# Moving the output projection, the router's steps and a placing of queries within the pipeline of a relative-position attention

**Trace summary.** How to read it: one execution, slowest core, us unless ns; L and a number is a source line. 1 busy time by engine, 2 the same in 40 slices (tenths; PEclk the granted TensorE clock), 3 DMA queues, 4 the chain that set the end, 5 groups by cost and what they waited for, 6 DMA issues and landing times. The chain is left out here.

```text
span 961.9 us, 23013 instructions
## 1 busy us (share of the span) xinstructions
PE 759.5 (79%) x8699; PEld 537.4 (56%) x8699; DVE 573.0 (60%) x1364; ACT 438.0 (46%) x1114; POOL 347.8 (36%) x430
## 2 busy tenths in 40 slices
PE   2789989798998989898229999926987888788835
PEld 1567767576776767686227777713544444444423
DVE  1599574656565575677623233325566878877676
ACT  2345655364554546364013232224775755654511
POOL 2151515142241515103640000044787775554610
PEclk9999999898997989799559999955899988997875
DMA  7414200010010001001155233014222202200000
GB/s 225 130 15 173 30 8 16 8 18 8 13 12 6 16 7 18 7 8 24 50 158 113 74 105 117 17 42 138 81 78 72 74 22 67 72 7 6 7 6 11
DMA packets 95714, 49.60 MB, mean 52 GB/s; under 512 B 59289, under 2 KB 89113, under 8 KB 94889
## 3 DMA queue, kind: packets, MB, share of 16 engines
q1 hardware_dynamic: 87120, 38.76, 15.7%
q10 hardware_dynamic: 6448, 5.26, 1.7%
q0 software_dynamic: 2048, 4.20, 1.5%
HBM read 34.53 MB, written 13.66 MB: 50 GB/s over the span
## 5 line engine op out<-in xcount | busy, mean ns | idle before, releaser
L737 ACT ACTIVATE probs<-bank,negmax 128x256 f32<-128x256 f32 x256 | 119.0, 473 | 85.9 <-DVE negmax L826 83.0
L563 PE MATMUL bank<-VT,pT 128*32 128x128 f32 (+1 forms) x4096 | 130.8, 271 | 3.8 <-DVE om L834 3.8
L1930 DVE TENSOR_REDUCE L_negmax<-bank 128x2 f32<-128x512 f32 x128 | 87.9, 691 | 64.8 <-PE bank L1525 61.9
L744 ACT ACTIVATE pT<-bank 128x512 f32<-128x512 f32 x128 | 76.5, 598 | 96.9 <-PE bank L537 96.3
L563 PEld LDWEIGHTS bank<-VT,pT 128*32 128x32 f32 x4096 | 102.3, 114 | 27.8 <-issue 26.0
L826 DVE TENSOR_REDUCE negmax<-bank 128x2 f32<-128x512 f32 x128 | 87.6, 684 | 35.0 <-PE bank L527 34.6
L1722 POOL TENSOR_TENSOR L_pT_masked<-L_pT,causal 128x512 f32<-128x512 f32 x64 | 84.1, 1316 | 44.6 <-ACT L_pT L1842 44.5
L521 PE MATMUL bank<-keys,Qc 64*128 64x256 f32 x512 | 79.1, 431 | 14.6 <-DVE Qr L406 8.6
L537 PE MATMUL bank<-ident,probs 128*128 128x128 f32 x512 | 83.8, 289 | 3.7 <-ACT pT L744 3.7
L527 PE MATMUL bank<-EK,Qr 128*128 128x160 f32 (+2 forms) x512 | 85.8, 314 | 0.0
L527 PEld LDWEIGHTS bank<-EK,Qr 128*128 128x128 f32 x512 | 72.0, 205 | 23.4 <-issue 23.4
(11 more groups left out here) (239 smaller groups left out, 1332.3 us busy)
## 6 DMA issues: line engine op xcount, KB each, us to landing
Q<-qk_parts_dram SPq DMA_DIRECT2D x15, 288.0 KB
K<-qk_parts_dram SPq DMA_DIRECT2D x45, 96.0 KB
G<-mod_rows_dram SPq DMA_DIRECT2D x2, 2048.0 KB, 10.4
W_sb<-in_W12T SPq DMA_DIRECT2D x8, 512.0 KB, 4.5
qk_parts_dram<-qk_parts SPq DMA_DIRECT2D x8, 384.0 KB, 2.8
expert_in<-zeros SPq DMA_DIRECT2D x8, 320.0 KB, 3.5
xe<-expert_in SPq DMA_DIRECT2D x8, 320.0 KB, 3.2
expert_out<-ye ACTq DMA_DIRECT2D x8, 320.0 KB, 5.4
```

The costliest lines, as they stand in the source:

```text
L563: mm = pe.matmul(out, pT[:, u % 2, jj, c, rows], vals, start=(n == 0), stop=(n == 1), skip_group_check=True)
L737: a = act.activation(probs[:, u % 4, jj, :], S_bank[u % 4][:, jj * S:(jj + 1) * S], ACT.Exp, bias=negmax[:, u % 4, jj:jj + 1], accum_out=s ...
L744: act.activation(pT[:, u % 2, :, :, :], PT_bank[:].rearrange("p (j c n) -> p j c n", j=2, c=2), ACT.Identity).then_inc(pT_ready, 1)
L1930: dve.tensor_reduce(negmax[:, i // MG % 2, :, i % MG], S_bank[i % NS][:].rearrange("p (c n) -> p c n", c=TB), AX.X, ALU.max, negate=True). ...
```

**Timings so far.**

| what | value |
|---|---|
| time, median of 3 runs | 965.53 us (965.4 to 967.96) |
| the profiled execution's own time | 963.7 us |
| its span in the profile | 961.9 us |
| busy share of TensorE / VectorE / ScalarE / GpSimd | 79% / 60% / 46% / 36% |
| mean granted clock of TensorE | 0.879 |

**Reference program.**

```python
# first attention (16 heads of 8), per batch; h = layernorm(x) * (1 + ca) + sa
q, k, v = (proj(W, b) for W, b in ((Wq, bq), (Wk, bk), (Wv, bv)))
logits = einsum('bhqd,bhkd->bhqk', q, k) + einsum('bhqd,qkd->bhqk', q, rk)   # rk, rv: embK[idx], embV[idx]
w = softmax(logits)
out = einsum('bhqk,bhkd->bhqd', w, v) + einsum('bhqk,qkd->bhqd', w, rv)
x = x + ga * (out.reshape(..., 128) @ Wo.T + bo)
# what the router and the experts read
h = layernorm(x) * (1 + cb) + sb
xn = layernorm(h) * ln_gamma + ln_beta
logits = xn @ Wr.T            # softmax, top 2 of 8 experts follow
```

**Modification.** The output projection stands at steps 8 and 9 instead of 9 and 10, and the third projection (values and queries by token) at 6 instead of 5. The router's two moments stand at 10 and 11 instead of 11 and 12. Its second scaling on VectorE stands at 13 instead of 14, while its transposes on TensorE and their copy on ScalarE stay at 14; the logits stay at 15. On GpSimd the two powers of the router stand between the two placings of queries instead of behind both.

```diff
-        PROJECT_AT = (3, 4, 5)
-        FINISH_AT = (9, 10)
-        ROUTE_AT = (11, 12, 14, 15)
+        PROJECT_AT = (3, 4, 6)
+        FINISH_AT = (8, 9)
+        ROUTE_AT = (10, 11, 13, 15)
+        TURN_ROUTE_AT = 14
...
         # tensor
-                    if not first and k in ROUTE_AT:
-                        route(b - 1, ROUTE_AT.index(k))
+                    if not first and k in (TURN_ROUTE_AT, ROUTE_AT[3]):
+                        route(b - 1, 2 if k == TURN_ROUTE_AT else 3)
...
         # gpsimd
                 if not last:
                     far_keys(b + 1, 1 - par)
                     spread_queries(b + 1, 0)
-                    for s in range(2):
-                        place_queries(b + 1, 1 - par, s)
+                    place_queries(b + 1, 1 - par, 0)
                 if not first:
                     power(r_var, 2 * (b - 1), rvar, rrstd, r_rstd)
                     power(r_var, 2 * (b - 1) + 1, rvar, rrstd, r_rstd)
                 if not last:
+                    place_queries(b + 1, 1 - par, 1)
                     far_values(b + 1, 1 - par)
...
         # scalar
-                    if not first and k == ROUTE_AT[2]:
+                    if not first and k == TURN_ROUTE_AT:
                         route(b - 1)
```

**Estimate beforehand.** TensorE was taken to set the pace in the first attention (32 to 480 us). Savings of 22 + 9 + 17 = 48 us at most, less about 10, gave 38 us: 928 us, 912 to 950 in 8 of 10 cases.

**Effect.** Faster: a run takes 2.4% less time than it did.

| kernel | time, median (runs) |
|---|---|
| before | 965.46 us (960.45 to 967.96, 4 runs) |
| changed | 940.35 us (938.01 to 944.58, 4 runs) |

The ratio is 0.9761, with a 95% interval of 0.9724 to 0.9799: 25 us faster, in the range of 912 to 950 and 12 us short of the 928 that was forecast. The profiled execution of the changed kernel took 940.3 us, its span is 938.4 us, and the mean granted clock rose from 0.879 to 0.898.

A forecast was written before the change was run, and what follows sets the result against it.

The forecast's parts named there:

- While VectorE needs about 14 us, TensorE has about 14.7: Between output projection and router's transposes: TensorE's own work covers VectorE's chain, so the wait vanishes or shrinks below 1 us.
- Router's waits: TensorE's waits for the router's normalised rows inside the batches, seven of about 3.2 us: 22 us to be saved.
- Third projection: TensorE's seven waits of the third projection for ScalarE in the first attention: 9 us at most to be saved.
- Taken back by new waits: New short waits, with VectorE nearly as late as TensorE, and the last batch together take back about 10 us.
- Clock: Slow matmuls behind each router wait regain clock: 2.5 us for each of seven batches, 17 us.
- The third projection finds ScalarE done: 9 us at most.: Placed a step later, the third projection no longer waits for ScalarE in the first attention: at most 9 us saved.
- 2.5 us of clock for each of seven, 17 us.: Low clock behind the router's waits: 4 of 11 us lost in one batch, 2.5 us counted for each of seven.
- The last batch should take back: In the last batch the router's choice shares VectorE; with new short waits this takes back about 10 us.
- The route to a slower kernel: Second placing, behind the second power, ends near 236; next batch's scores wait and the clock falls: 970 us, slower chance 0.04.

The follow-up runs named there:

- the kernel with the placings out of the way: Changed kernel with both placings of queries ahead of both powers and the third projection at step 5, both as before the change: 933.76 us, ratio 0.9709.

**Why the prediction was right, and where its size was off.**

**The main cause.** The kernel became 25 us faster because TensorE got more work of its own ahead of the router's transposes. VectorE's chain from the output projection to the router's normalised rows starts one step sooner, so that TensorE has 14.3 us of own work behind the output projection where it had 10.3, and the scaling, a step ahead of its transposes, keeps VectorE's instructions in between the same. TensorE's wait for the rows fell from 3.20 us in each batch to 1.35 in most, and to nothing in the last. With only these steps new, and the third projection and the placings of queries as before the change, the kernel took 933.76 us, against 963.37 for the kernel before measured beside it. With output projection and moments alone put back to their old steps it took 975.06 us, 35 more than the changed kernel's 940.35, and the wait was 4.92 us. A part of those 35 us is not the step's: placings of queries on GpSimd then held VectorE up by 3.1 us in each of six batches, in the changed kernel by 2.5. The scaling's step by itself is worth about 1.3 us in a batch (in the last batch, where nothing is placed, a wait of 1.96 us instead of 3.25). The clock goes with the waits: in one batch the 6.7 us behind the wait of 3.20 us ran at a granted clock of 0.50, those behind 1.35 us at 1.00, and over six batches 14.0 of the 21.9 us gained are TensorE's shorter busy time for the same matmuls. With waits of 4.92 us the clock over these batches was 0.91, before the change 0.92, after it 0.97. That the steps carry the gain was forecast, and holds.

**"While VectorE needs about 14 us, TensorE has about 14.7": the step that failed.** TensorE took 15.3 us, 14.3 of its own work and 1.0 of a new wait for VectorE's product `om`. VectorE took 16.6. In it the second scaling took 2.31 us instead of 0.60, and the multiplication by the gate 1.23 instead of 0.43, each held until a placing of queries on GpSimd (3.71 us) ended. The forecast looked at the moved placing only for its reader, the next batch's scores, which it reached in time: it ended at 227.9, and they began at 232.2. It did not ask what VectorE does meanwhile. Where the instruction lies beside the placing decides, as four kernels show:

| third projection | powers between the placings | powers behind both |
|---|---|---|
| at step 6 | 940.35 us (scaling 2.31, gate 1.23) | 947.23 us (residual's addition 3.70 instead of 0.43, gate 1.21) |
| at step 5 | 938.36 us (scaling 2.31, gate 0.43) | 933.76 us (gate 1.09, scaling 0.59) |

In the last one the wait at the transposes is gone from nearly all batches. The Trainium skill states this mechanism, on the page "SBUF — State Buffer", section "SBUF: two separate sides": GpSimd and VectorE share a port pair by an exclusive lock, which a VectorE instruction needs in a two-port mode or, against a GpSimd instruction that reads SBUF, with two inputs from SBUF, and whichever comes second stands still until the first is over. The traces agree: the instructions held are SBUF to SBUF and end within 0.8 us behind the placing, while the product read from PSUM (`om`) took its usual 0.34 us beside one.

**The sum, term by term.** Router's waits, 22 us forecast: 32.3 fell to 21.4, so 10.9. This term was mis-sized. Inside the batches 9.8 us of waiting were left (1.4 in the kernel with the placings out of the way), and the wait behind the last batch grew from 9.6 to 11.6. Third projection, 9 us forecast: 9.1. Taken back by new waits, about 10 forecast: 12.3. Clock, 17 us forecast: 14.0. That makes 22 us where 38 were forecast, and the profiled span fell by 23.5.

**"The third projection finds ScalarE done: 9 us at most."** The wait of 1.32 us went, but one of 0.70 us for the copy of the turned probabilities came in its place, and the later placing held up the multiplication by the gate. With this move alone taken back the kernel took 938.36 us: beside the rest of the change it is worth nothing measurable. Where both placings run ahead of the powers it even costs 13 us (933.76 and 947.23 us).

**"2.5 us of clock for each of seven, 17 us."** From the first batch's transposes to the last's, TensorE's busy time for the same matmuls fell by 14.0 us and its idle time by 7.9. So this term came near, and the clock, not the waits, was the larger part of the gain. The forecast took 4 us lost from 11 us at a mean clock of 0.63, a little high: of these 11 us TensorE was idle for 3.2, and the low clock of 0.50 over the other 6.73 us behind the wait costs 3.4 us and not 4. The gain is spread unevenly: of the first four batches measured in this way, those without the loop's jump went from clocks of 0.97 and 0.91 to 1.00, those with it only from 0.93 and 0.89 to 0.94.

**What the forecast did not count: the jump of the loop.** Behind it TensorE waits for no data; the trace marks it "issue". This wait grew from 2.87 to 4.15 us at one jump and from 2.23 to 3.73 at the other, as the first scores behind the jump come about 6 us after the transposes in either kernel (6.6 and 6.2 before, 6.4 and 5.9 after), and the clock is low behind them: 0.71 and 0.70 in the next 10 us. Why the scores come at that time is not shown. With the loop written out the changed kernel took 924.04 us and the kernel before 954.32 us: the loop costs 16 us after the change and about 9 before it, the latter with a spread of the runs of 12 us. The Trainium skill, "Runtime: NRT & Kernel Launch", section "Instruction fetch mechanics", says that a taken branch to a place outside the fetched pages stalls until its page is fetched. That the waits vanish with the jump agrees; that TensorE waits for its page no run here shows, as the packets of the instruction queue do not tell their engine and stand also where there is no such wait.

**"The last batch should take back" part of the gain** was wrong in sign: between its transposes and those of the batch before it gained the most but for one, 51.5 us to 46.7. GpSimd places no queries there, and its transposes do not wait at all.

**The shortfall of 12 us** (940 against 928): the kernel with the placings out of the way was 6.6 us faster, so about half of it is VectorE held up by GpSimd. The jump of the loop may be the rest, as the change is worth about 30 us instead of 25 with the loop written out, but these 5 us are not clear of the spread of the runs (4 to 12 us). The route to a slower kernel, scores waiting for late queries, did not occur.

**What to carry to other kernels.**

When work is moved in a schedule, list for the moved instruction both its readers and what runs beside it at that moment, on VectorE for a GpSimd instruction and the other way round; a GpSimd pass over SBUF can stretch a 0.4 us VectorE instruction to its own end. Two moves that each look neutral or bad alone may be good together, as they place the same long instruction. Removing a wait ahead of a loop's jump gives less than elsewhere, since the jump's own wait may take some of it back (here 1.2 and 2.7 us gained in the batches with a jump, 3.6 and 5.9 in their neighbours): read the gain batch by batch.

**What the runs showed of the hardware.**

- A two-input or scaling instruction of VectorE between SBUF operands was held up while a 3.7 us `tensor_tensor` of GpSimd ran: 3.70 us for 0.43 (addition), 3.70 for 0.60 (two scalings). A product with one input from PSUM was not (0.34 us beside a placing).
- A jump back in the instruction stream cost TensorE 3.7 to 4.2 us without work in the changed kernel. Writing out the loop of three passes took 16 us off, the low clock behind the two jumps included.
- Over six batches the change brought more through the clock (14.0 us of busy time) than through the idle time itself (7.9 us); behind waits of 1.35 us a batch without the loop's jump ran at a granted clock of 1.00, behind waits of 3.2 us at 0.91 to 0.97.
